# Feed-forward of a vision tower on one core: scales, clamps and the residual addition moved between engines

## The chip, the cores and the metric

The kernel runs on one core of a Trainium2 chip. The metric is the time of one execution on the device in microseconds (us), the median of the runs. The core has five engines that run their own instruction streams in order and meet at semaphores: TensorE (PE, matmuls into the memory PSUM), VectorE (DVE), ScalarE (ACT), GpSimd (POOL) and SyncE (SP, which here issues DMA transfers).

## The reference, cut to what matters

2304 tokens of 256 channels pass a patch embedding, one attention layer over 36 tokens per image, and a feed-forward layer whose three products are quantised ("bitlinear"):

```python
def act_quant(x):
    scale = 127.0 / clip(max(abs(x), axis=-1), EPS, None)      # EPS = 1e-5
    return clip(round(x * scale), -128, 127) / scale
def weight_quant(w):
    scale = 1.0 / clip(mean(abs(w)), EPS, None)
    return clip(round(w * scale), -1, 1) / scale
def bitlinear(x, w):
    return act_quant(x) @ weight_quant(w).T
g = bitlinear(x, w_gate)              # x: layer norm of h, 256 channels
u = bitlinear(x, w_up)                # 1024 channels each
h2 = square(relu(g)) * u
out = h + bitlinear(h2, w_down)       # back to 256 channels
```

## The kernel before, in words

The feed-forward works on 18 tiles of 128 tokens (the partitions). Every engine runs a function `slot(s)` for s = -9 to 19; the slots from -9 to -4 lie between instructions of the last attention groups, those from -3 on run by themselves. Each engine's order inside a slot is written out by hand; waits are on counting semaphores. In slot s the stages of different tiles meet:

- Input side, in pairs of tiles. `pair_at(s, lead)` gives the pair p = (s + lead)/2 where that is whole. Lead 9 (odd slots): TensorE transposes the attention output into PSUM (L970), VectorE adds it to `h` (L1346) and takes mean and variance (L1349, L1355). Lead 8 (even slots): ScalarE makes the square root `std` (L1105), VectorE its reciprocal `rstd` (L1362); GpSimd normalises into `xn` (L1468, leads 8 and 7). Lead 6 (even slots): VectorE takes the largest absolute value `xmax` (L1367), clamps it at EPS against a broadcast column `eps` (L1371, `xabs`), takes the reciprocal (L1373, `xinv`) and multiplies by a broadcast column of 127 (L1377, `xscale`). Lead 5: ScalarE makes the integers `xq` (L1112), and GpSimd the product `unit` = xabs^3 times the weight scales (L1480, L1482, L1484). Lead 4: TensorE transposes `xq` (L957), ScalarE keeps it (L1122).
- Gate: TensorE `project` (L925) for tile s+3 in slot s, ScalarE `relu` (L1099) for tile s+2, GpSimd `square` (L1476) for tile s+2.
- Up: TensorE `project` (L925) for tile s+1, first in its slot, after VectorE has finished the product of tile s.
- VectorE, tile s: product square * up into `act_h` (L1330), maximum `hmax` (L1333), `habs` = max(hmax * unit, EPS) (L1338), reciprocal `hinv` (L1340), `hscale` = hinv * unit * 127 (L1342). Then follow its steps of the pairs (lead 9 or leads 8 and 6).
- Down: ScalarE makes the integers `hq` of tile s (L1128), SP transposes them by DMA into `hqT` (L759), TensorE multiplies tile s-1 at the end of slot s (L990, L991) into one PSUM bank. ScalarE scales the product by `deq` into `down` (L1137), GpSimd adds `down` of tile s-2 to `h` (L1492), SP stores tile s-3 (L764). `deq` is made on GpSimd (L1489). Leftover output products of the attention layer (L871, `late_out`) run on TensorE in slots -3 to 2.

The profile names memory that is used twice by its first name: `xnT_hi` is relu, `xnT_lo` is square, `qt_memory` is act_h, xn, xq or an hq, `qp` is an hq, hqT, xqT or down.

## Time and profile before

| | |
|---|---|
| median of 3 runs | 401.57 us (401.29 to 402.23) |
| profiled execution, own time | 400.8 us |
| its span in the profile | 399.0 us |
| busy over the span | PE 310.1 us, DVE 307.3, ACT 242.2, POOL 134.4 |
| mean granted TensorE clock | 0.915 of full speed |
| feed-forward slots, first product on VectorE to the end | 313.7 to 399.0 us |

A row of the profile in order of time gives start, duration, engine, line, operation, tile written <- tiles read, shapes and, in brackets, idle time in front and what ended it. Of several instructions in one row (x3), the duration runs from the start of the first to the end of the last.

### The profile page before, as it was taken

Reading aid. Unit: us, or ns where it says so; the run is one execution under the profiler, and the core shown is the slowest. Engines: PE = TensorE matmul, PEld = TensorE weight load, DVE = VectorE, ACT = ScalarE, POOL = GpSimd, SP = SyncE. Lnnn points to the kernel's source line nnn. Section 1 sums busy time; section 2 is a strip of 40 time slices with the busy share of each in tenths; the row PEclk is TensorE's granted clock in tenths of the full one; section 3 lists DMA queues with packets and bytes.
Section 4 is the critical chain, followed back from the end, with each engine's and each line's share of the span. In section 5 each row is a group of like instructions: output and inputs, shape, how many; then the busy total and the mean of one; then the engine's idle time right before and its main releaser. Section 6 shows DMA issues by size and latency. Waiting matters only on the chain.

```text
span 399.0 us, 8351 instructions
## 1 busy us (share of the span) xinstructions
PE 310.1 (78%) x3026; PEld 240.7 (60%) x3035; DVE 307.3 (77%) x760; ACT 242.2 (61%) x430; POOL 134.4 (34%) x223
## 2 busy tenths in 40 slices
PE   0799979575845949899898989987777998666863
PEld 0699979454634728587685858855554665333432
DVE  2268997776976697778888887788868689999981
ACT  2165557647272673757658675764764677778762
POOL 0232332130335222202222040221234657887772
PEclk9999999977895866899899998989698999999998
DMA  8957800012220518426174562726061232335344
GB/s 300 364 145 265 290 2 0 2 51 85 60 75 9 124 65 182 133 89 184 62 163 147 148 173 68 184 73 177 21 174 64 75 56 66 81 79 118 82 119 119
DMA packets 69321, 46.60 MB, mean 117 GB/s; under 512 B 43680, under 2 KB 68512, under 8 KB 68768
## 3 DMA queue, kind: packets, MB, share of 16 engines
q1 hardware_dynamic: 68992, 45.97, 40.8%
q8 instruction: 24, 0.39, 0.4%
q10 hardware_dynamic: 288, 0.10, 0.2%
q14 instruction: 17, 0.14, 0.1%
HBM read 13.55 MB, written 2.36 MB: 40 GB/s over the span
## 4 chain that ended last, share of the span: by engine, by line
PE 36%; DVE 21%; ACT 8%; issue 7%; POOL 4%; DMA 3%; ACTq 0%; POOLq 0%; SPq 0%
PE ps L788 11%; PE ps L871 10%; PE ps L813 5%; POOL a L1509 3%; DVE hmax L1333 3%; DVE qt_memory L1330 3%; PE ps L925 3%; PE ps L835 2%; DVE y L1314 2%; DVE total L1281 2%; DVE qp L1231 2%; DMA qp<-qp 2%; PE ps L855 2%; ACT qp L1063 2%; ACT e L1141 2%
## 5 line engine op out<-in xcount | busy, mean ns | idle before, releaser
L871 PE MATMUL ps<-z_memory,ow_hi 128*128 128x288 f16 x288 | 61.6, 302 | 0.1
L1503 POOL TENSOR_TENSOR e<-s,top 128x64 f32<-128x64 f32 (+4 forms) x40 | 18.5, 496 | 112.4 <-DVE top L1274 112.4
L1063 ACT ACTIVATE qp<-ps,qbias 128x288 f16<-128x288 f32 x72 | 35.3, 500 | 31.3 <-PE ps L788 31.1
L1231 DVE SCALAR_TENSOR_TENSOR qp<-ps,qbias,qp 128x288 f16<-128x288 f32 x72 | 35.6, 514 | 19.9 <-ACT qp L1063 19.7
L788 PE MATMUL ps<-xnT_hi,wq_hi 128*128 128x288 f16 x144 | 43.8, 304 | 2.6 <-PEq L124 2.6
L1314 DVE TENSOR_TENSOR y<-ps,y 72x512 f16<-72x512 f32 x56 | 36.5, 682 | 10.1 <-ACT y L1082 10.0
L788 PE MATMUL ps<-xnT_lo,wq_hi 128*128 128x288 f16 x144 | 43.5, 302 | 0.0
L871 PE MATMUL ps<-z_memory,ow_lo 128*128 128x288 f16 x144 | 43.3, 301 | 0.0
L788 PE MATMUL ps<-xnT_hi,wq_lo 128*128 128x288 f16 x144 | 43.3, 300 | 0.0
L855 PE MATMUL ps<-aT,v 108*72 108x512 f16 x64 | 27.7, 453 | 19.7 <-DVE y L1314 14.2
L1476 POOL TENSOR_TENSOR xnT_lo<-xnT_hi 128x1024 f32<-128x1024 f32 x18 | 34.1, 1894 | 22.2 <-ACT xnT_hi L1099 21.7
L1082 ACT CAST y<-ps 72x512 f16<-72x512 f32 x56 | 30.9, 584 | 17.4 <-PE ps L857 17.0
L1509 POOL TENSOR_TENSOR a<-e,rtotal 128x64 f32<-128x64 f32 (+4 forms) x40 | 22.7, 602 | 44.4 <-DVE rtotal L1286 44.4
L871 PEld LDWEIGHTS ps<-z_memory,ow_hi 128*128 128x128 f16 x288 | 28.2, 103 | 13.1 <-issue 3.0
L451 PE MATMUL ps<-tokw_hi,xT_hi 128*128 128x256 f32 x108 | 32.9, 305 | 0.7 <-DVE xT_lo L330 0.7
L813 PE MATMUL ps<-kst,qt_memory 72*128 72x8 f16 (+3 forms) x768 | 21.1, 174 | 14.2 <-DVE qt_memory L1245 14.2
L451 PE MATMUL ps<-tokw_hi,xT_lo 128*128 128x256 f32 x108 | 31.3, 289 | 0.0
L451 PE MATMUL ps<-tokw_lo,xT_hi 128*128 128x256 f32 x108 | 31.3, 289 | 0.0
L813 PEld LDWEIGHTS ps<-kst,qt_memory 72*128 72x128 f16 x768 | 20.8, 99 | 15.5 <-issue 15.2
L925 PE MATMUL ps<-wuT,qp 128*128 128x512 bf16 x67 | 17.5, 378 | 11.6 <-DVE qt_memory L1330 9.6
L436 PE MATMUL ps<-ident,xo 128*128 128x128 f32 x108 | 16.9, 298 | 11.0 <-POOL xo L238 9.4
L855 PEld LDWEIGHTS ps<-aT,v 108*72 108x72 f16 x64 | 8.0, 125 | 28.5 <-DVE y L1314 16.3
(175 smaller groups left out, 840.0 us busy)
## 6 DMA issues: line engine op xcount, KB each, us to landing
qT_memory<-qp SPq DMA_DIRECT2D x72, 144.0 KB
z_memory<-y SPq DMA_DIRECT2D x63, 144.0 KB
xr<-in_x_dram SPq DMA_DIRECT2D x2, 2304.0 KB, 11.4
xr<-in_x_dram SPq DMA_DIRECT2D x2, 1152.0 KB, 8.3
out_dram<-h SPq DMA_DIRECT2D x18, 128.0 KB, 2.0
z_memory<-qT_memory SPq DMA_DIRECT2D x9, 144.0 KB
wd<-in_L_attn_Wd_w_dram SPq DMA_DIRECT2D x2, 576.0 KB
z_memory<-in_L_attn_out_w_dram SPq DMA_DIRECT2D x9, 128.0 KB
```

The costliest lines, as they stand in the source:

```text
L451: mm = pe.matmul(ps[:, 4 + u, 0:C], a[:, u, c, :], wt[:, c, :], start=(c == 0 and n == 0), stop=(c == FC - 1 and n == 2))
L788: mm = pe.matmul(ps[0:m, Q_BANKS[c % 3], 0:GT], w, tokens, start=(n == 0), stop=(n == 3 * KC - 1))
L813: mm = pe.matmul(dst, rows, keys, start=(part == 0), stop=(part == 2))
L855: pe.matmul(ps[0:L, Y_BANKS[i % 3], :].rearrange("p (h j t) -> p j h t", j=NJ, t=T8), v[:, i, :], aT[:, n, b * NJ * P:(b + 1) * NJ * P], s ...
L871: mm = pe.matmul(ps[:, out_bank(g, m), 0:GT], w[:, c, m * P:(m + 1) * P], z[:, g % 2, c, part, :], start=(n == 0), stop=(n == 3 * LC - 1))
L925: mm = pe.matmul(ps[:, banks + half, :], xqT[:, t // 2 % 2, t % 2, kc, :], weights[:, kc, half * 512:(half + 1) * 512], start=(kc == 0), s ...
L1063: nc.scalar.activation(qp[:, c, 0, :].rearrange("p (r w) -> p r w", w=GRID), by_row(ps[:, Q_BANKS[c % 3], 0:GT]), ACT.Identity, bias=qbias ...
L1082: nc.scalar.copy(y_of(g)[:, :, 0, i * TOK:i * TOK + NJ * T8], y_psum(i)).then_inc(y_hi, 1)
L1231: dve.scalar_tensor_tensor(out=qp[:, c, 1, :].rearrange("p (r w) -> p r w", w=GRID), in0=by_row(ps[:, Q_BANKS[c % 3], 0:GT]), scalar=qbias ...
L1314: dve.tensor_tensor(y_of(g)[:, :, 1, i * TOK:i * TOK + NJ * T8], y_psum(i), y_of(g)[:, :, 0, i * TOK:i * TOK + NJ * T8], ALU.subtract).the ...
L1476: pool.tensor_tensor(square[:, s % 2, :], relu[:, s % 2, :], relu[:, s % 2, :], ALU.mult).then_inc(square_done, 1)
L1509: ins = pool.tensor_tensor(seg(a, n), seg(e, n), per_tile(rtotal, n), ALU.mult)
```

## The change

- `hscale` is now the reciprocal alone. VectorE makes `habs` = max(hmax / 127, least), where `least` = EPS / (127 * xabs^3 * weight scales) is new: GpSimd makes its inverse `least_inv` (one more tensor_scalar per pair, `gu_scale` has a second column for it), VectorE the reciprocal (lead 4).
- `xscale` likewise: `xabs` = max(xmax, EPS) / 127, one column per instruction (two tensor_scalar instead of one tensor_tensor), and then the reciprocal. The multiplication by the column `most_whole` and that column are gone.
- `deq` = habs * unit * down weight scale.
- The down product is no longer copied by ScalarE and added by GpSimd. VectorE does both in one scalar_tensor_tensor for tile s-2, behind `hscale` of tile s. `down_kept` becomes `final`, and the down product alternates between PSUM banks 0 and 1.

```diff
-            IS, US, SS = 4, 3, 4
-            IN_BANK, GATE_BANK, UP_BANK, DOWN_BANK = 3, 4, 6, 0
+            IS, US, SS = 3, 4, 3
+            IN_BANK, GATE_BANK, UP_BANK, DOWN_BANKS = 3, 4, 6, (0, 1)
...
                     if tile_in(s - 1):
                         pe.wait_ge(hq_turned[(s - 1) % 2], 16 * ((s + 1) // 2))
-                        if s >= 2:
-                            pe.wait_ge(down_kept, s - 1)
+                        if s >= 3:
+                            pe.wait_ge(final, s - 2)
                         else:
-                            pe.wait_ge(out_kept, 2 * LATE_OUT)
+                            pe.wait_ge(out_kept, 2 * LATE_OUT if s == 1 else 2 * GROUPS - 1)
...
-                    if tile_in(s - 1):
-                        act.wait_ge(down_psum, s)
-                        act.wait_ge(deq_done, s)
-                        if s >= 3:
-                            act.wait_ge(final, s - 2)
-                        nc.scalar.activation(down[:, (s - 1) % 2, :], ps[:, DOWN_BANK, 0:C], ACT.Identity, scale=deq[:, (s - 1) % 2:(s - 1) % 2 + 1]).then_inc(down_kept, 1)
...
                     dve.wait_ge(mean_steps, 3)
-                    dve.tensor_scalar(gu_scale[:, :], gu_scale[:, :], 127.0 ** -3, None, ALU.mult).then_inc(mean_steps, 1)
+                    dve.tensor_scalar(gu_scale[:, 1:2], gu_scale[:, 0:1], 127.0 / EPS, None, ALU.mult).then_inc(mean_steps, 1)
...
-                        dve.wait_ge(unit_steps, US * (s // 2 + 1))
+                        dve.wait_ge(least_done, s // 2 + 1)
                         if s >= 2:
                             dve.wait_ge(deq_done, s - 1)
-                        dve.tensor_scalar(habs[:, s % 2:s % 2 + 1], hmax[:, :], unit[:, s:s + 1], EPS, ALU.mult, ALU.max).then_inc(scale_steps, 1)
+                        dve.tensor_scalar(habs[:, s % 2:s % 2 + 1], hmax[:, :], 1.0 / 127, least[:, s:s + 1], ALU.mult, ALU.max).then_inc(scale_steps, 1)
                         dve.wait_ge(scale_steps, n + 2)
-                        dve.reciprocal(hinv[:, :], habs[:, s % 2:s % 2 + 1]).then_inc(scale_steps, 1)
-                        dve.wait_ge(scale_steps, n + 3)
-                        dve.tensor_scalar(hscale[:, s % 2:s % 2 + 1], hinv[:, :], unit[:, s:s + 1], 127.0, ALU.mult, ALU.mult).then_inc(scale_steps, 1)
+                        if s >= 2:
+                            dve.wait_ge(hq_done, s - 1)
+                        dve.reciprocal(hscale[:, s % 2:s % 2 + 1], habs[:, s % 2:s % 2 + 1]).then_inc(scale_steps, 1)
+                    if tile_in(s - 2):
+                        dve.wait_ge(down_psum, s - 1)
+                        dve.wait_ge(deq_done, s - 1)
+                        dve.scalar_tensor_tensor(out=tile_of(s - 2), in0=ps[:, DOWN_BANKS[s % 2], 0:C], scalar=deq[:, s % 2:s % 2 + 1],
+                                                 in1=tile_of(s - 2), op0=ALU.mult, op1=ALU.add).then_inc(final, 1)
...
-                        dve.tensor_tensor(xabs[:, p % 2, :], xmax[:, :], eps[:, 0:1].to_broadcast([P, 2]), ALU.max).then_inc(in_steps, 1)
+
+                        for i in range(2):
+                            ins = dve.tensor_scalar(xabs[:, p % 2, i:i + 1], xmax[:, i:i + 1], EPS, 1.0 / 127, ALU.max, ALU.mult)
+                        ins.then_inc(in_steps, 1)
                         dve.wait_ge(in_steps, n + 2)
-                        dve.reciprocal(xinv[:, :], xabs[:, p % 2, :]).then_inc(in_steps, 1)
-                        dve.wait_ge(in_steps, n + 3)
                         if p >= 2:
                             dve.wait_ge(xq_done, 2 * (p - 1))
-                        dve.tensor_tensor(xscale[:, p % 2, :], xinv[:, :], most_whole[:, 0:1].to_broadcast([P, 2]), ALU.mult).then_inc(in_steps, 1)
+                        dve.reciprocal(xscale[:, p % 2, :], xabs[:, p % 2, :]).then_inc(in_steps, 1)
+                    p = pair_at(s, 4)
+                    if p is not None:
+                        dve.wait_ge(unit_steps, US * p + 4)
+                        dve.reciprocal(least[:, 2 * p:2 * p + 2], least_inv[:, p % 2, :]).then_inc(least_done, 1)
...
-                        pool.tensor_scalar(unit[:, 2 * p:2 * p + 2], xcube[:, :], gu_scale[:, 0:1], None, ALU.mult).then_inc(unit_steps, 1)
+                        pool.tensor_scalar(unit[:, 2 * p:2 * p + 2], xcube[:, :], gu_scale[:, 0:1], 1.0, ALU.mult, ALU.mult).then_inc(unit_steps, 1)
+                        if p >= 2:
+                            pool.wait_ge(least_done, p - 1)
+                        pool.tensor_scalar(least_inv[:, p % 2, :], xcube[:, :], gu_scale[:, 1:2], 1.0, ALU.mult, ALU.mult).then_inc(unit_steps, 1)
                     if tile_in(s):
                         pool.wait_ge(scale_steps, SS * s + 2)
                         if s >= 2:
-                            pool.wait_ge(down_kept, s - 1)
-                        pool.tensor_scalar(deq[:, s % 2:s % 2 + 1], habs[:, s % 2:s % 2 + 1], wmean[:, 2:3], 1.0 / 127, ALU.mult, ALU.mult).then_inc(deq_done, 1)
-                    if tile_in(s - 2):
-                        pool.wait_ge(down_kept, s - 1)
-                        pool.tensor_tensor(tile_of(s - 2), tile_of(s - 2), down[:, s % 2, :], ALU.add).then_inc(final, 1)
+                            pool.wait_ge(final, s - 1)
+                        pool.tensor_scalar(deq[:, s % 2:s % 2 + 1], habs[:, s % 2:s % 2 + 1], unit[:, s:s + 1], wmean[:, 2:3], ALU.mult, ALU.mult).then_inc(deq_done, 1)
```

## Rows read from the trace of the kernel before

**Rows 1.** The page's first line: span of the profiled execution

```profile
span 399.0 us, 8351 instructions
```

**Rows 2.** Busy time by engine in a stretch: stretch, length, engines, clock, DMA

```profile
327.40:370.30 42.90, 30.96 (x199) 18.59 (x203) 40.93 (x84) 32.17 (x46) 34.57 (x52) 1.00 0.34 80
```

**Rows 3.** VectorE in time, slot 6 to slot 8: start, duration, line, tiles

```profile
344.69 1.19 DVE L1330 TENSOR_TENSOR qt_memory<-xnT_lo,ps 128x1024 f32<-128x1024 f32 x1
...
347.17 0.21 DVE L1338 TENSOR_SCALAR habs<-hmax,unit 128x1 f32<-128x1 f32 x1
347.42 0.16 DVE L1340 RECIPROCAL hinv<-habs 128x1 f32<-128x1 f32 x1
347.62 0.21 DVE L1342 TENSOR_SCALAR hscale<-hinv,unit 128x1 f32<-128x1 f32 x1
347.75 0.15 DVE L1362 RECIPROCAL rstd<-std 128x2 f32<-128x2 f32 x1
347.82 0.67 DVE L1367 TENSOR_REDUCE xmax<-qt_memory 128x2 f32<-128x512 f32 x1
348.52 0.44 DVE L1371 TENSOR_TENSOR xabs<-xmax,eps 128x2 f32<-128x2 f32 x1
349.00 0.17 DVE L1373 RECIPROCAL xinv<-xabs 128x2 f32<-128x2 f32 x1
349.20 0.16 DVE L1377 TENSOR_TENSOR xscale<-xinv,most_whole 128x2 f32<-128x2 f32 x1
349.31 1.22 DVE L1330 TENSOR_TENSOR qt_memory<-xnT_lo,ps 128x1024 f32<-128x1024 f32 x1
...
354.06 1.19 DVE L1330 TENSOR_TENSOR qt_memory<-xnT_lo,ps 128x1024 f32<-128x1024 f32 x1
```

**Rows 4.** L1371 alone, then L1377 alone, slots 4 to 10; GpSimd's square

```profile
331.00:370.30 39.30, 2.23 (x4) 1.00 0.36 84
...
331.00:370.30 39.30, 1.71 (x4) 1.00 0.36 84
...
346.12 1.90 POOL L1476 TENSOR_TENSOR xnT_lo<-xnT_hi 128x1024 f32<-128x1024 f32 x1 [0.65 <-ACT xnT_hi L1099]
```

**Rows 5.** Attention: a scalar_tensor_tensor on VectorE while GpSimd works

```profile
206.52 1.36 DVE L1231 SCALAR_TENSOR_TENSOR qp<-ps,qbias,qp 128x288 f16<-128x288 f32 x3
...
206.68 2.08 POOL L1503 TENSOR_TENSOR e<-s,top 128x64 f32<-128x64 f32 x5 [14.89 <-DVE top L1274]
```

**Rows 6.** ScalarE and TensorE around slots 2 and 3

```profile
325.80 0.47 ACT L1137 ACTIVATE qp<-ps,deq 128x256 f32<-128x256 f32 x1 [1.49 <-PE ps L991]
...
327.33 0.81 PE L925 MATMUL ps<-wgT,qp 128*128 128x512 bf16 x3 [0.48 <-ACT xnT_hi L1099]
...
332.24 0.60 PE L970 MATMUL ps<-ident,outT 128*128 128x128 f32 x4
```

**Rows 7.** VectorE in time, first instruction of slots 12, 13, 15 and 17

```profile
370.32 1.21 DVE L1330 TENSOR_TENSOR qt_memory<-xnT_lo,ps 128x1024 f32<-128x1024 f32 x1
...
373.39 1.21 DVE L1330 TENSOR_TENSOR qt_memory<-xnT_lo,ps 128x1024 f32<-128x1024 f32 x1
...
380.17 1.22 DVE L1330 TENSOR_TENSOR qt_memory<-xnT_lo,ps 128x1024 f32<-128x1024 f32 x1 [0.41 <-PE ps L925]
...
387.00 1.22 DVE L1330 TENSOR_TENSOR qt_memory<-xnT_lo,ps 128x1024 f32<-128x1024 f32 x1
```

**Rows 8.** The last tile through VectorE, ScalarE, TensorE, ScalarE, GpSimd

```profile
389.95 0.21 DVE L1342 TENSOR_SCALAR hscale<-hinv,unit 128x1 f32<-128x1 f32 x1
...
390.36 1.23 ACT L1128 ACTIVATE qp<-qt_memory,magic,hscale 128x1024 f16<-128x1024 f32 x1
...
394.40 1.05 PE L990 MATMUL ps<-wdT,qp 128*128 128x256 f16 x8 [1.94 <-DMA qp<-qp]
...
395.59 0.47 ACT L1137 ACTIVATE qp<-ps,deq 128x256 f32<-128x256 f32 x1 [2.62 <-PE ps L991]
...
396.14 0.72 POOL L1492 TENSOR_TENSOR h<-h,qp 128x256 f32<-128x256 f32 x1 [2.37 <-ACT qp L1137]
```

More of the change, by code:

```diff
@@ L514, in vit_tower @@
             xqT = after_moves[:, I:I + 4 * C].bitcast(BF16).rearrange("p (b i k t) -> p b i k t", b=2, i=2, k=KC)
-            down = after_moves[:, I + 4 * C:I + 8 * C].bitcast(F32).rearrange("p (b c) -> p b c", b=2)
             stats = sb("stats3", [P, 2, 6], F32, two)
@@ L524, in vit_tower @@
             xcube = sb("xcube", [P, 2], F32, two)
-            xinv = sb("xinv", [P, 2], F32, two)
             xscale = sb("xscale", [P, 2, 2], F32, two)
             unit = sb("unit", [P, TILES], F32, two)
+            least_inv = sb("least_inv", [P, 2, 2], F32, two)
+            least = sb("least", [P, TILES], F32, two)
             hmax = sb("hmax", [P, 1], F32, two)
             habs = sb("habs", [P, 2], F32, two)
-            hinv = sb("hinv", [P, 1], F32, two)
             hscale = sb("hscale", [P, 2], F32, two)
@@ L587, in vit_tower @@
             unit_steps = sem("unit_steps")
+            least_done = sem("least_done")
             xq_done = sem("xq_done")
@@ L1296, in weight_scales @@
                     dve.reciprocal(wscale[:, :], wmean[:, :]).then_inc(mean_steps, 1)
-                    dve.scalar_tensor_tensor(out=gu_scale[:, :], in0=wmean[:, 0:1], scalar=wmean[:, 0:1], in1=wmean[:, 1:2],
+                    dve.scalar_tensor_tensor(out=gu_scale[:, 0:1], in0=wmean[:, 0:1], scalar=wmean[:, 0:1], in1=wmean[:, 1:2],
                                              op0=ALU.mult, op1=ALU.mult).then_inc(mean_steps, 1)
                     dve.wait_ge(mean_steps, 3)
-                    dve.tensor_scalar(gu_scale[:, :], gu_scale[:, :], 127.0 ** -3, None, ALU.mult).then_inc(mean_steps, 1)
+                    dve.tensor_scalar(gu_scale[:, 1:2], gu_scale[:, 0:1], 127.0 / EPS, None, ALU.mult).then_inc(mean_steps, 1)
                 def clip_weights(n):
@@ L1518, in _ @@
                     slot(n)
-                pool.wait_ge(down_kept, TILES)
+                pool.wait_ge(final, TILES)
 _INS = ['x', 'L0_tok_W', 'L0_attn_latent_w', 'L0_attn_latent_b', 'L0_attn_Wd_w', 'L0_attn_Wd_b', 'L0_attn_out_w',
```

13 lines of the change are left out of this document (5 added, 8 removed).

## The prediction

> **What bounds the kernel now.** I read the page first, then busy time by stretch, then each engine in order of time from the last attention group to the end. The span is 399.0 us and the execution's own time 400.8 us, so 1.8 us lies around the span [rows 1]; the three timed runs have a median of 401.57 us, 0.77 us above the profiled one. The edits touch the feed-forward slots, which start near 313 us. From 327.4 to 370.3 us VectorE is busy 40.93 of 42.90 us, ScalarE 32.17, GpSimd 34.57, TensorE 30.96 [rows 2]: here VectorE sets the pace, and the reader is to see that its instructions follow each other with gaps of hundredths of a microsecond [rows 3]. So in this stretch an instruction more or less on VectorE counts by its start-to-start distance, and work taken from ScalarE and GpSimd counts only through what it holds up. Slot 6 takes 349.31 - 344.69 = 4.62 us, slot 7 takes 4.75 us [rows 3]; the product and its maximum are 2.48 us of each (344.69 to 347.17).
>
> **A tile's scale.** Before, the reciprocal starts at 347.42, the product that makes hscale at 347.62, and the next instruction at 347.75 [rows 3]: 0.20 + 0.13 = 0.33 us. The change leaves the reciprocal alone, and an instruction that doesn't need its result can follow 0.07 us after its start, as xmax (347.82) does after rstd (347.75) [rows 3]. That takes away 0.26 us per tile.
>
> **The residual on VectorE.** No PSUM times scalar plus SBUF of 256 columns is in the trace. The nearest row has the same form with 288 columns. From xmax (512 columns in 0.67 us) and the product (1024 in 1.22 us) a column costs 1.07 ns; one column alone costs 0.16 us, 0.21 with a scalar from memory [rows 3]. So 256 columns last 0.275 + 0.21 = 0.48 us and 288 last 0.52. Three of the latter in a row take 1.36 us [rows 5], so one starts (1.36 - 0.52)/2 = 0.42 us after another, and with 32 columns fewer 0.39 us. Bounds: 0.30 (the columns alone) and 0.53 (nothing overlaps). I take 0.39, because the near row is of this form. Per tile the sum is -0.26 + 0.39 = +0.13 us: by itself this part makes VectorE longer. In slots 4 to 11 that is 8 x 0.13 = +1.04 us.
>
> Does GpSimd hold it up? It reads one SBUF tensor, and the three in rows 5 lie over GpSimd's five subtractions (206.68 to 208.76) with their distances unchanged. I put nothing.
>
> **The clamps.** L1371 needs 0.16 us when nothing is in its way (as L1377 at 349.20 does), but starts at 348.52 and ends at 348.96, just behind GpSimd's queue: the four L1371 of slots 4 to 10 take 2.23 us in place of 0.64, and the four L1377 1.71 in place of 0.64 [rows 4]. Both read two SBUF tensors while GpSimd squares or adds. Their excess is 1.59 + 1.07 = 2.66 us, on the engine that sets the pace. L1377 disappears. L1371 becomes two tensor_scalars of one column. L1338 at 347.17 is a one-column tensor_scalar inside GpSimd's square (346.12 to 348.02) and takes its 0.21 us [rows 3, 4]. So I take the whole 2.66 us as gone; the other bound is that the first clamp still waits and 1.59 us stay.
> Unblocked, the old chain costs 0.51 us from the start of L1371: its 0.16 us and the gap of 0.04 at 348.96, then 0.20 (349.00 to 349.20) and 0.11 (to 349.31) [rows 3]. The new one costs 0.07 to the second clamp, 0.20 to the reciprocal, 0.07 to the added `least` reciprocal and 0.11 on: 0.45. That is -0.06 x 4 = -0.24 us. `least` waits for GpSimd's work of the slot before and stands at the end of its own slot, about 4.6 us on [rows 3], so it does not stall.
> The Trainium skill, in "VectorE: DVE Perf Modes", section "Mode 2×_2P — use both read ports for one tensor", speaks against the edit: a tensor_scalar from SBUF to SBUF may take both read ports, for which, by "SBUF — State Buffer", section "Who interferes with whom", it and GpSimd exclude each other. If this reached one column, the sum would be 1.59 us worse; L1338 above, which has one source too, shows no such wait.
>
> **GpSimd and ScalarE.** GpSimd gains `least_inv` of two columns once per pair and loses an addition of 256 columns, 0.72 us, per tile [rows 8]; the new one is surely shorter than one of the two that go; ScalarE loses a copy of 0.47 us per tile. What hides GpSimd's new one is its own free time, 8.3 us of 42.9 [rows 2]; without that, it would delay the square by less than 0.72 us per pair. New wait on GpSimd: deq(s) needs `final`, the VectorE pass of slot s; normalise and the next square queue behind it. That pass ends about 0.5 us after hscale, when the square of the slot still runs [rows 3, 4], so nothing is added. On TensorE the down product waits for a pass of the slot before, and it has two banks: no wait. SP's output store follows `final`, which comes a slot ahead of its place; its queue gains nothing.
>
> **Entry (slots 2 and 3).** ScalarE idles 1.49 us until the down product, copies it at 325.80, and only then makes relu; TensorE idles 0.48 us for that relu before the gate at 327.33 [rows 6]. With the copy gone, that wait goes. VectorE is then ready earlier still, but slot 3 needs the transposes that TensorE ran at 332.24 [rows 6]; they come at least 0.48 us earlier. I take -0.6 us (0.48 for TensorE, and a tenth because VectorE came to them late).
>
> **Tail.** From slot 12 on no xmax is left. Slots 12 to 16 take 387.00 - 370.32 = 16.68 us, though a slot without a wait takes 373.39 - 370.32 = 3.07 [rows 7]; the rest are stalls such as the 0.41 us at 380.17, TensorE being late because relu sat behind the down copy. New: 5 x (3.07 + 0.13) + 0.07 for the last `least` = 16.07, -0.61 us. What is late next is the loop through hscale, hq 1.24, transposing DMA, down product 1.15, up product about 1: with 394.40 - 391.59 = 2.8 us for the DMA [rows 8] it is 6.2 to 6.3 us, against 2 x 3.20 = 6.4 us in which VectorE needs it. Just enough.
>
> **End.** hscale of the last tile ends 0.25 us earlier (390.16 to 389.91); hq followed the copy of another tile and started 0.20 us after hscale; copy and addition took 395.59 to 396.86, 1.27 us, and one pass of 0.48 us that starts some 0.04 later makes -0.75 [rows 8].
>
> **Sum:** +1.04 - 2.66 - 0.24 - 0.60 - 0.61 - 0.25 - 0.20 - 0.75 = -4.27 us. Span 394.7, the execution's own time 396.5, and from the median of 401.57 it is 397.3 us.
>
> **The rivals.**
> 1. The clamps still wait for GpSimd: for it, L1371 does; against it, L1338. 397.3 + 1.6 = 398.9 us. Chance 0.10.
> 2. The pass costs its upper bound, 0.53 us: 14 slots (4 to 17) x 0.14 = +2.0, 399.3 us. Rows 5 speak against it. Chance 0.10. Both together eat the gain, +3.6, 400.9 us, and the change does nothing that can be measured: 0.06.
> 3. More than I sum: the pass at 0.30 us (14 x 0.09 = 1.3 less), 396.0 us, or slot 3 not bound by TensorE. Chance 0.08.
> 4. Slower. VectorE is in order, and in slot s it now waits for the down product of tile s-2, with xmax, the clamps and the next product behind it. From hscale to the end of that product are 0.04 + 1.24 + 2.8 + 1.15 = 5.2 us, and VectorE comes to the pass 2 x 3.2 - 0.1 = 6.3 us later, so there is 1.1 us of slack. If the transposes land 1.6 us later than in rows 8, each of 14 slots stalls 0.5 us: +7.0, 404.3 us. It decides from a stall of 5.1/14 = 0.36 us per slot on. Rows 7 show stalls of this size in the old order, but for TensorE and relu. Chance 0.06.
> The forecast has 0.60. Its own range is 396.3 to 398.3 us.
>
> **Chances.** A difference of 0.2%, 0.8 us, is about what a measurement of this kernel can tell. Under 400.8: the forecast, rivals 1 and 2 alone, and 3, 0.88; I put 0.86. Same: 0.07. Slower: 0.07. The range reaches from rival 3 to beyond rival 2: 395.9 to 400.0 us.
>
> **What would show it.** No row of the feed-forward on VectorE above its unblocked duration (clamps 0.16 to 0.21 us each); slots with xmax near 4.4 us and without near 4.9; the new pass at 0.48 us with no idle time in front, but for the last two tiles; gate of slot 2 without its wait; VectorE's product in slot 17 at about 384 us. Clamps of 0.3 us or more would show rival 1, idle time in front of the pass, released by the down product, rival 4. The prediction is wrong if VectorE isn't what sets the pace once the blocked instructions are gone.

## The result, and the profile after the change

| | before | after |
|---|---|---|
| median of the timed runs | 401.94 us (400.91 to 403.51, 20 runs) | 399.98 us (397.99 to 402.39, 20 runs) |
| ratio after / before | | 0.9948, interval 0.9933 to 0.9962 |
| profiled execution: own time, span, mean TensorE clock | 400.8, 399.0, 0.915 | 400.97, 398.9, 0.904 |

The change makes the kernel faster by 0.52%, about 2.1 us. The forecast was 4.27 us. The sign was right, the size was twice what came. 399.98 us lies at the upper edge of the stated range (395.9 to 400.0) and outside the forecast's own (396.3 to 398.3). The two profiled spans are equal within 0.1 us, so two single traces don't show the gain; it has to be read by stretch.

VectorE in time, slot 6 to slot 8 of the kernel after (start, duration, line, tiles), beside [rows 3]:

```profile
344.58 1.19 DVE L1321 TENSOR_TENSOR qt_memory<-xnT_lo,ps 128x1024 f32<-128x1024 f32 x1
...
347.31 0.16 DVE L1333 RECIPROCAL hscale<-habs 128x1 f32<-128x1 f32 x1
347.39 0.48 DVE L1337 SCALAR_TENSOR_TENSOR h<-ps,deq,h 128x256 f32<-128x256 f32 x1
347.79 0.16 DVE L1358 RECIPROCAL rstd<-std 128x2 f32<-128x2 f32 x1
347.86 0.67 DVE L1363 TENSOR_REDUCE xmax<-qt_memory 128x2 f32<-128x512 f32 x1
348.56 0.22 DVE L1369 TENSOR_SCALAR xabs<-xmax 128x1 f32<-128x1 f32 x2
348.81 0.17 DVE L1374 RECIPROCAL xscale<-xabs 128x2 f32<-128x2 f32 x1
348.89 0.15 DVE L1378 RECIPROCAL least<-least_inv 128x2 f32<-128x2 f32 x1
348.95 1.20 DVE L1321 TENSOR_TENSOR qt_memory<-xnT_lo,ps 128x1024 f32<-128x1024 f32 x1
...
353.84 1.19 DVE L1321 TENSOR_TENSOR qt_memory<-xnT_lo,ps 128x1024 f32<-128x1024 f32 x1
```

The reader is to see the pass of 0.48 us with the next instruction 0.40 us behind its start (347.39 to 347.79), both clamps in 0.22 us where one took 0.44, and slots of 4.37 and 4.89 us where the forecast had 4.4 and 4.9. Busy time by stretch, beside [rows 2] (stretch, length, then PE, PEld, DVE, ACT, POOL, clock, DMA share, GB/s):

```profile
327.40:370.30 42.90, 32.87 (x215) 19.80 (x217) 40.32 (x93) 29.70 (x39) 30.51 (x52) 1.00 0.37 80
390.20:399.00 8.80, 4.20 (x18) 2.38 (x18) 0.97 (x2) 0.77 (x1) 0.34 (x1) 0.51 0.39 105
```

The same last stretch of the kernel before:

```profile
390.20:399.00 8.80, 2.31 (x18) 1.60 (x18) 0.00 (x0) 2.34 (x4) 2.40 (x4) 0.81 0.42 116
```

ScalarE and GpSimd are relieved and VectorE stays the engine that sets the pace. But in the last 8.8 us the same 18 matmul instructions now take 4.20 us instead of 2.31, at a granted clock of 0.51 of full instead of 0.81. The chain that ended last, in order of time, of the kernel after, from the last tile's hq on:

```profile
389.73 1.25 ACT qp L1125
390.98 0.02 issue
391.00 3.08 DMA qp<-qp
394.08 0.05 issue
394.13 1.89 PE ps L987 x8
396.02 0.23 PE ps L988
396.24 0.03 issue
396.27 0.48 DVE h L1337
```

In [rows 8] the down product starts 4.04 us after hq (390.36 to 394.40) and takes 1.05 us with its offset's matmul ending 1.15 after the start; here it is 4.40 us and 2.10. The third new thing stands in the tail. TensorE, then VectorE, of the kernel after, around slot 12 and 13:

```profile
374.98 1.05 PE L987 MATMUL ps<-wdT,qp 128*128 128x256 f16 x8 [2.44 <-DMA qp<-qp]
```

```profile
372.38 1.20 DVE L1321 TENSOR_TENSOR qt_memory<-xnT_lo,ps 128x1024 f32<-128x1024 f32 x1
...
376.17 0.48 DVE L1337 SCALAR_TENSOR_TENSOR h<-ps,deq,h 128x256 f32<-128x256 f32 x1 [0.89 <-PE ps L988]
377.09 1.22 DVE L1321 TENSOR_TENSOR qt_memory<-xnT_lo,ps 128x1024 f32<-128x1024 f32 x1 [0.43 <-PE ps L922]
```

The transposing DMA of tile 11 was issued at 370.06 and its down product starts at 374.98, 4.92 us later where its neighbours show 3.1. VectorE stands 0.89 us before the pass and 0.43 before the product behind it. Slot 13 takes 4.71 us instead of 3.22.

With the starts of the products as marks (slot 4, 12 and 17), the two profiled executions, and the repeated trace of e1 below, divide like this:

| stretch | before | after | e1 | forecast |
|---|---|---|---|---|
| start to first `y` of the last attention group | 293.01 | 294.56 (+1.55) | 294.90 (+1.89) | 0 |
| from there to the product of slot 4 (entry) | 41.75 | 40.76 (-0.99) | 40.78 (-0.97) | -0.60 |
| slots 4 to 11 | 35.56 | 33.75 (-1.81) | 33.75 (-1.81) | -1.86 |
| slots 12 to 16 | 16.68 | 17.72 (+1.04) | 16.21 (-0.47) | -0.61 |
| product of slot 17 to the end | 12.0 | 12.1 (+0.1) | 12.1 (+0.1) | -1.20 |

Three things are to be explained: the end, which gives nothing; the late DMA; and the first stretch, which the change hardly touches and which is over 1.5 us later.

### The profile page after: what moved, and what is told of

It is laid out like the page before. It is cut to its first block, busy times and chain, and to the rows that moved or that the text cites. A ratio compares the mean times of both kernels' runs of the same rounds, so it can differ in the third digit from the quotient of the medians.

```text
span 398.9 us, 8348 instructions
## 1 busy us (share of the span) xinstructions
PE 312.2 (78%) x3026; PEld 242.2 (61%) x3035; DVE 305.3 (77%) x768; ACT 234.3 (59%) x412; POOL 125.0 (31%) x214
## 4 chain that ended last, share of the span: by engine, by line
PE 37%; DVE 21%; ACT 8%; issue 7%; POOL 4%; DMA 3%; DVEq 0%; SPq 0%; POOLq 0%
PE ps L785 11%; PE ps L868 11%; PE ps L810 5%; DVE hmax L1324 4%; DVE qt_memory L1321 4%; POOL a L1510 3%; PE ps L922 3%; PE ps L832 2%; DVE total L1272 2%; DVE qp L1222 2%; PE ps L852 2%; DMA qp<-qp 2%; ACT qp L1060 2%; DVE y L1305 2%; ACT e L1132 2%
## 5 line engine op out<-in xcount | busy, mean ns | idle before, releaser
L852 PE MATMUL ps<-aT,v 108*72 108x512 f16 x64 | 27.6, 452 | 19.6 <-DVE y L1305 14.1
L987 PE MATMUL ps<-wdT,qp 128*128 128x256 f16 x144 | 20.4, 289 | 9.1 <-DMA qp<-qp 5.3
```

The source lines that it names most:

```text
L852: pe.matmul(ps[0:L, Y_BANKS[i % 3], :].rearrange("p (h j t) -> p j h t", j=NJ, t=T8), v[:, i, :], aT[:, n, b * NJ * P:(b + 1) * NJ * P], s ...
```

## The experiments

The kernel before ran beside each of them. "Gain" is the ratio's distance from 1, times the time of before.

| label | median (runs) | before | ratio, interval | gain |
|---|---|---|---|---|
| e1 changed kernel again | 400.13 (12) | 402.25 | 0.9966, 0.9948 to 0.9984 | 1.4 |
| e9 changed kernel, third time | 400.17 (11) | 401.71 | 0.9959, 0.9940 to 0.9979 | 1.6 |
| e2 kernel before again | 401.96 (12) | 402.25 | 0.9994, 0.9975 to 1.0013 | 0.2 |
| e3 TensorE filled | 398.31 (6) | 402.25 | 0.9914, 0.9889 to 0.9939 | 3.5 |
| e10 TensorE filled, again | 398.59 (6) | 401.71 | 0.9912, 0.9882 to 0.9941 | 3.5 |
| e7 before, TensorE filled | 402.12 (12) | 402.43 | 0.9996, 0.9968 to 1.0023 | 0.2 |
| e13 filled in slots 17 and 18 | 399.69 (6) | 403.04 | 0.9920, 0.9896 to 0.9943 | 3.2 |
| e14 filled from slot 12 on | 400.87 (12) | 403.04 | 0.9957, 0.9940 to 0.9974 | 1.7 |
| e4 pass one slot later | 399.93 (11) | 402.25 | 0.9942, 0.9924 to 0.9961 | 2.3 |
| e11 later and filled | 397.81 (6) | 401.71 | 0.9899, 0.9872 to 0.9927 | 4.1 |
| e5 chains only | 401.48 (12) | 402.43 | 0.9966, 0.9938 to 0.9994 | 1.4 |
| e12 chains only, filled | 399.72 (12) | 401.71 | 0.9947, 0.9925 to 0.9969 | 2.1 |
| e6 pass only | 403.02 (12) | 402.43 | 1.0010, 0.9982 to 1.0037 | -0.4 |
| e8 one clamp of two columns | 399.92 (12) | 402.43 | 0.9936, 0.9909 to 0.9963 | 2.6 |
| e15 start as before | 398.63 (6) | 403.04 | 0.9898, 0.9863 to 0.9933 | 4.1 |
| e16 start as before, again | 398.21 (6) | 402.68 | 0.9899, 0.9855 to 0.9942 | 4.1 |
| e17 before, tile moved | 402.36 (12) | 402.68 | 0.9993, 0.9966 to 1.0021 | 0.3 |
| e18 all together | 398.13 (6) | 402.68 | 0.9884, 0.9842 to 0.9927 | 4.7 |

### The two kernels once more (e1, e9, e2)

No edit; e1 and e9 are the changed kernel, e2 the kernel before.

> The changed kernel itself, once more, for a second trace beside a second set of timed runs. The first trace has two things that the sum did not hold: the transposing DMA of tile 11 landed 4.9 us after its issue where others took 2.8 to 3.1, and VectorE stood 0.89 us in front of the new pass in slot 13 and 0.43 us after it; and the last two down products ran at half the clock, 1.89 us in place of 1.05. Theory A (the late landing and the clock are chance, each in some executions only): this trace differs in at least one of them; the ratio to the kernel before stays at 0.993 to 0.997. Theory B (both are a result of the change): both are there again, in the same slots. Against either: a first stage that is longer by 1.5 us in the first trace is chance, and the first product of attention after it starts within 0.5 us of the kernel before's here.

> The changed kernel a third time, beside its filled form on the same chip. If the lower clock at the end belongs to the change, the last down product takes 1.89 us again, as in its two traces so far and in those of the two variants with the pass; ratio to the kernel before 0.994 to 0.997. If it is chance with even odds, a trace with 1.05 us is as likely as not.

> The kernel before, once more, as a control: ratio 1.000 within 0.002. Its trace tells how long the transposing DMAs of the down side take from issue to the down product in an order that has no pass behind them, and whether its last down products ever run at half the clock. Theory A: landings of 4 us and more and products of 1.9 us are found here too in one of the two traces, or could be; theory B: none, all landings 2.7 to 3.5 us and all down products 1.05 us, as in its first trace.

TensorE's last two down products in e1:

```profile
389.70 1.05 PE L987 MATMUL ps<-wdT,qp 128*128 128x256 f16 x8 [2.06 <-DMA qp<-qt_memory]
...
392.95 1.89 PE L987 MATMUL ps<-wdT,qp 128*128 128x256 f16 x8 [2.05 <-DMA qp<-qp]
```

The last product took 1.89 us again, and again in e9. The late DMA did not come back in either: slots 13 to 16 are 3.22 to 3.23 us in e1. In e2, the old code shows both: a landing of 3.79 us (tile 11) with a slot of 4.26 us in place of 3.20, and at the end

```profile
394.21 1.89 PE L990 MATMUL ps<-wdT,qp 128*128 128x256 f16 x8 [1.36 <-DMA qp<-qt_memory]
...
397.30 1.89 PE L990 MATMUL ps<-wdT,qp 128*128 128x256 f16 x8 [0.99 <-DMA qp<-qp]
```

So a late landing is chance in both kernels. In the four traces that have one at tile 11 (e2, after, e3, e16) slots 12 to 16 are 0.9 to 1.5 us longer than without. The +1.04 in the table's column of after is that chance; e1 has -0.47. The first stretch of e1, which I had expected near that of before, is 1.89 us longer again. A last product at half clock is possible in the old code too; whether it is usual there is the question of e7. The product of slot 4 stands at 336.63 in e2 and at 334.76 in the first trace of the same code, so the first stretch alone varies by 1.9 us between executions.

The three traces of the changed kernel are not all there is to go by, as each timed run has its mean granted clock on record. It is at most 0.909 in all 43 runs of the changed kernel; in 47 of 130 runs of the kernel before it is 0.914 or 0.915, and in 11 of the 18 filled runs below (e3, e10, e13) 0.914 to 0.918. A mean doesn't say where the clock was lost, but the fill touches the end alone. So the changed kernel loses it at the end in its runs too, and not by the chance of three traces.

### Filling TensorE's idle time at the end (e3, e10, e7, e13, e14)

Products whose result nothing reads are put before the down product, while TensorE waits for its DMA.

```diff
+            FILLED = {15: 5, 16: 5, 17: 5, 18: 5}
...
+                    if s in FILLED:
+                        for _ in range(FILLED[s]):
+                            pe.matmul(ps[:, 2, :], ident16[:, :], wdT[:, 0:2, :], start=True, stop=True)
                     if tile_in(s - 1):
                         pe.wait_ge(hq_turned[(s - 1) % 2], 16 * ((s + 1) // 2))
```

e3 and e10 are this on the changed kernel, e7 on the kernel before; e13 has `{17: 5, 18: 5}`, and e14 `{12: 3, 13: 3, 14: 3, 15: 5, 16: 5, 17: 5, 18: 5}`.

> The changed kernel with five more matmuls of 512 columns on TensorE, into a PSUM bank that nobody reads, in front of the down product in each of slots 15 to 18, where TensorE waits for the DMA anyway. Nothing else is changed. Theory C (the lower clock at the end costs about 0.99 us: 0.84 for the product and 0.15 for the closing matmul): the last down products take 1.05 us again and the time falls by 0.8 to 1.0 us, ratio to the kernel before 0.992 to 0.993. Rival (the clock at the end costs nothing that a timed run sees, since it is high in most executions): within 0.2 us of the changed kernel. A third way: the fill delays the down product, and the time rises.

> The changed kernel with the five extra matmuls in slots 15 to 18, once more: its first six runs were 0.45% below those of the unchanged form, with an interval too wide to weigh the term. Theory C (the fall of the clock costs 0.99 us in this kernel): all down products at 1.05 us, and 0.8 to 1.2 us below the changed kernel, ratio to the kernel before 0.991 to 0.993. Rival (the first six were lucky): within 0.4 us of the changed kernel.

> The kernel before with the same five matmuls of 512 columns ahead of the down product in each of slots 15 to 18. Its two traces differ: the last two down products took 1.05 us in one and 1.89 in the other. Theory C1 (the clock at the end falls in most executions of either kernel): it gains 0.8 to 2 us here too, ratio 0.995 to 0.998, and the lower clock is no part of the missing gain. Theory C2 (the change makes it fall more often, because TensorE has more idle time ahead of the last products): within 0.4 us of the kernel before.

> The changed kernel with the five extra matmuls in slots 17 and 18 only. Theory G (only the last down product's clock matters, and the fall comes after slot 16): as good as filling slots 15 to 18, 1.6 us below the changed kernel, last product 1.05 us. Rival (the fall has its cause in slots 15 and 16, where TensorE is busy little already): the last products stay at 1.89 us and the time is within 0.5 us of the changed kernel, or above it, since the extra matmuls then run at half the clock in front of the last product.

> The changed kernel with three extra matmuls in each of slots 12 to 14 and five in each of slots 15 to 18. If in some executions the clock falls ahead of slot 15, this is 0.3 to 0.8 us below the form with slots 15 to 18 (ratio to the kernel before 0.988 to 0.990). If not, it is the same, or up to 0.6 us above it, because three matmuls, 0.64 us, stand in front of the down product of slots 12 to 14, where TensorE has 0.5 us to spare.

TensorE at the end of e3:

```profile
391.85 1.05 PE L991 MATMUL ps<-wdT,qp 128*128 128x256 f16 x8 [0.98 <-DMA qp<-qt_memory]
...
392.84 1.24 PE L983 MATMUL ps<-wdT,ident 128*128 128x512 f16 x5
395.10 1.05 PE L991 MATMUL ps<-wdT,qp 128*128 128x256 f16 x8 [1.02 <-DMA qp<-qp]
```

The five products lie in the wait (2.07 us in the kernel after, 0.98 here with the fill), and the down products are back at 1.05 us. From the product of slot 17 to the end it is 11.13 us in e3 against 12.1. The kernel gains 3.5 us over before, twice (e3, e10). The same fill gives the kernel before nothing that can be measured: 0.9996, though its interval (0.9968 to 1.0023) would hide a gain of up to 1.3 us. Without a fill the last down product took 1.89 us in all seven traces of the changed kernel and its unfilled variants (after, e1, e9, e4, e8, e15, e16) and in one of three of the old code (e2, not the first trace or e17). So the fall of the clock costs the changed kernel about 1 us that it usually doesn't cost the old one: shown by the fill for the changed kernel, and by the traces and the clocks of the runs, more than by e7, for the old one. Beside the changed kernel on the same chip, e3 is 1.8 us faster than e1 and e10 1.6 us faster than e9. With six filled runs each, spread over 3.3 and 2.4 us, this is not shown to be more than the 1 us of one product. Filling the last two slots alone (e13) is nearly as good, with all down products at 1.05 us. Filling from slot 12 on (e14) is not: there the last down product starts 4.16 us after its DMA's issue and takes 1.89 us all the same, and its 12 runs lie with those of the changed kernel. So this fill didn't keep the clock behind a DMA that came late, in one trace.

### The pass one slot later (e4, e11)

`final` for tile s-3 in slot s, with three PSUM banks and three columns of `deq`, so that VectorE never reaches the pass before its down product. e11 has the fill of e3 as well, in another bank.

```diff
-                    if tile_in(s - 2):
-                        dve.wait_ge(down_psum, s - 1)
-                        dve.wait_ge(deq_done, s - 1)
+                    if tile_in(s - 3):
+                        dve.wait_ge(down_psum, s - 2)
+                        dve.wait_ge(deq_done, s - 2)
```

> The changed kernel with the VectorE pass for tile s-3 in slot s in place of tile s-2, three PSUM banks and three columns of deq. It gives a late transposing DMA one more slot, 3.2 us, before VectorE stands at the down product. Theory D (head of line: VectorE waiting in front of the pass is what loses the time when a landing is late): no idle time in front of the pass in slots 3 to 17, and the time falls by 0.5 to 1.4 us against the changed kernel on the average of its runs, and its spread becomes smaller. Rival (the late landing holds TensorE's queue, so the up product of the next tile comes late and VectorE waits for that instead): the idle time moves from the pass to the product of the slot after, and the time is within 0.3 us of the changed kernel.

> The changed kernel with the pass one slot later and the extra matmuls, both. The pass one slot later gave nothing by itself in timed runs, so: as the filled form within 0.4 us. If the two add up in executions with a late landing, 0.5 us less than the filled form.

In e4 the pass has no idle time in front in slots 3 to 17, so the edit does what it should. The kernel's ratio, 0.9942, is that of the changed kernel (0.9948, 0.9966, 0.9959). VectorE's order is not where the gain went, as far as the runs can tell; the trace itself has no late landing behind slot 2, so what the new order does to one isn't seen. The last down product took 1.89 us here too. With the fill, e11 is no more than 0.6 us better than e3 and e10, less than their intervals.

### Each half alone (e5, e6, e12)

e5 has the shorter chains and the clamps, with the copy left on ScalarE and the addition on GpSimd; e12 is e5 with the fill. e6 has the old chains and clamps, and the residual in one pass. The core of e6 against the kernel before:

```diff
+                    if tile_in(s - 2):
+                        dve.wait_ge(down_psum, s - 1)
+                        dve.wait_ge(deq_done, s - 1)
+                        dve.scalar_tensor_tensor(out=tile_of(s - 2), in0=ps[:, DOWN_BANKS[s % 2], 0:C], scalar=deq[:, s % 2:s % 2 + 1],
+                                                 in1=tile_of(s - 2), op0=ALU.mult, op1=ALU.add).then_inc(final, 1)
...
-                    if tile_in(s - 2):
-                        pool.wait_ge(down_kept, s - 1)
-                        pool.tensor_tensor(tile_of(s - 2), tile_of(s - 2), down[:, s % 2, :], ALU.add).then_inc(final, 1)
```

> The changed kernel with the residual as before: ScalarE scales and copies the down product, GpSimd adds it; the shorter chains and the one-column clamps stay. By the terms of the prediction: 8 x -0.26 for the shorter scale, -0.24 and -2.66 for the clamps, two tail slots x -0.26, -0.25 at the end, together -5.9 us, ratio to the kernel before 0.985, and so faster than the whole change. Rival: with VectorE shorter the wait goes to ScalarE, whose relu stands behind the down copy and whose down copy stands behind the transposing DMA; then slots take 3.5 us and more wherever VectorE needs less, and the gain is 2.5 to 3.5 us, ratio 0.991 to 0.994.

> The kernel before with the VectorE pass alone (two PSUM banks, no copy on ScalarE, no addition on GpSimd); the scale chains and the clamps are those of before. By the terms of the prediction: 8 x +0.39 for the pass, -1.07 because no addition is in the way of L1377, -0.6 at the entry, 5 x (3.07 + 0.39) = 17.3 against 16.68 in the tail, -0.95 at the end: +1.1 us, ratio 1.003. The clamps (L1371 of before) stay above 0.16 us where GpSimd squares. Rival: the pass frees more than it costs, because GpSimd and ScalarE are out of the way, and the ratio is 0.997 or less.

> Shorter chains and one-column clamps with the residual left on ScalarE and GpSimd, plus the extra matmuls in slots 15 to 18. In its trace without them, from the first y of the last group to the product of slot 17 it took 90.25 us against 90.7 for the whole change, and lost it after that: 14.1 us to the end in place of 12.0, with down products of 1.5 to 1.7 us. Theory F (the end was lost to the clock alone): with the clock kept the end takes 12.0 us, 102.2 us in all against 101.8 for the filled form of the change, ratio 0.991 to 0.993. Rival (relu behind the down copy holds TensorE, whatever the clock): 13 us and more at the end, ratio 0.995 or more.

My number for e5 was missed by far: slots 4 to 11 took 31.55 us, 4.0 less than before, but the whole gains only 1.4 us. VectorE, then ScalarE, in the tail of e5 show why:

```profile
375.65 1.22 DVE L1329 TENSOR_TENSOR qt_memory<-xnT_lo,ps 128x1024 f32<-128x1024 f32 x1 [1.01 <-PE ps L924]
379.23 1.22 DVE L1329 TENSOR_TENSOR qt_memory<-xnT_lo,ps 128x1024 f32<-128x1024 f32 x1 [0.65 <-PE ps L924]
382.81 1.22 DVE L1329 TENSOR_TENSOR qt_memory<-xnT_lo,ps 128x1024 f32<-128x1024 f32 x1 [0.65 <-PE ps L924]
```

```profile
378.31 0.47 ACT L1136 ACTIVATE qp<-ps,deq 128x256 f32<-128x256 f32 x1 [1.06 <-PE ps L990]
378.68 1.02 ACT L1098 ACTIVATE xnT_hi<-ps 128x1024 f32<-128x1024 f32 x1
```

ScalarE waits 1.06 us for the down product, copies it and only then makes relu, TensorE's up product waits for relu, and VectorE for that one: 3.58 us per slot, where it would need 2.9. A VectorE that is faster only waits longer. And the last three down products took 1.73, 1.52 and 1.61 us, 14.1 us from the product of slot 17 to the end. In e12 the end is 12.7 us with every down product at 1.05 us; the copy and the addition are still in it. Its ratio, 0.9947, and its end lie between what the two theories had, so the clock is part of what e5 lost, and ScalarE's order the rest.

e5 also shows what the new clamp does by itself, since GpSimd has its old work there. All four pairs of clamps of slots 4 to 10 fall into a square and none waits. VectorE and GpSimd in slot 6 of e5:

```profile
348.36 1.90 POOL L1480 TENSOR_TENSOR xnT_lo<-xnT_hi 128x1024 f32<-128x1024 f32 x1
...
349.52 0.22 DVE L1372 TENSOR_SCALAR xabs<-xmax 128x1 f32<-128x1 f32 x2
```

In e6 slots 4 to 11 took 36.19 us, +0.63 us; +2.05 was expected. The clamps are the old ones, and this is VectorE at two of them:

```profile
307.93 0.99 DVE L1368 TENSOR_TENSOR xabs<-xmax,eps 128x2 f32<-128x2 f32 x1
...
348.20 0.19 DVE L1368 TENSOR_TENSOR xabs<-xmax,eps 128x2 f32<-128x2 f32 x1
```

The clamp can still be held up (0.99 us at 307.93, inside GpSimd's square of 307.01 to 308.90), but in slots 4 to 10 it never is, 0.16 to 0.19 us. The square of slot 6 runs from 345.31 to 347.20, and the clamp, now behind the pass, starts at 348.20. In the kernel before it was the addition that lay there (the clamp of [rows 3] ends at 348.96):

```profile
348.22 0.73 POOL L1492 TENSOR_TENSOR h<-h,qp 128x256 f32<-128x256 f32 x1
```

Of the 2.66 us, 1.6 us were spent before the end of such an addition and 1.0 us before the end of a square. So the block goes by either half of the change, by the form in e5 and by GpSimd's lost addition in e6, and can be gained once only. The pass costs 8 x 0.39 = 3.12 us in these slots; less 2.57 us of block that is +0.55, for +0.63 measured. That is why the halves don't add up in slots 4 to 11, where they gain 4.0 and -0.6 us alone and 1.8 together. For the whole kernel it is the other way round: 1.4 and -0.4 us alone, and about 2 together, because the pass takes away the copy for which e5 waits in the tail. The last down product took 1.89 us in e6 and 1.61 in e5, so a lower clock at the end was met with either half, in one trace each.

### One clamp of two columns (e8)

```diff
-                        for i in range(2):
-                            ins = dve.tensor_scalar(xabs[:, p % 2, i:i + 1], xmax[:, i:i + 1], EPS, 1.0 / 127, ALU.max, ALU.mult)
-                        ins.then_inc(in_steps, 1)
+                        dve.tensor_scalar(xabs[:, p % 2, :], xmax[:, :], EPS, 1.0 / 127, ALU.max, ALU.mult).then_inc(in_steps, 1)
```

> The changed kernel with one tensor_scalar of two columns in place of two of one column for the clamp. Theory E (a tensor_scalar of two columns can use both read ports and then waits for GpSimd): L1369 takes 0.16 us where GpSimd is idle and up to 1 us behind its square, as L1371 did before; time 0.5 to 1.6 us above the changed kernel. Rival (only an instruction with two SBUF tensors waits): 0.16 us each time, and 5 x 0.07 us less than the changed kernel.

VectorE in e8, the clamp that falls into GpSimd's square (307.96 to 309.85) and the next one:

```profile
308.88 1.00 DVE L1368 TENSOR_SCALAR xabs<-xmax 128x2 f32<-128x2 f32 x1
...
318.62 0.17 DVE L1368 TENSOR_SCALAR xabs<-xmax 128x2 f32<-128x2 f32 x1
```

In the kernel after, the two clamps of one column at the same place, inside the square of 308.09 to 309.98:

```profile
309.01 0.22 DVE L1369 TENSOR_SCALAR xabs<-xmax 128x1 f32<-128x1 f32 x2
```

With two columns a tensor_scalar waits 0.8 us for GpSimd's square to end, with one column it doesn't. The wait of two columns is seen once, at a place where VectorE waits anyway; in slots 4 to 10 of e8 and of the changed kernel the clamp doesn't meet the square. One column inside a square is seen in e5 above as well. The time is that of the changed kernel or a little better. Clamping a column at a time is right in its reason and buys nothing measurable here, after the addition has left GpSimd.

### The beginning of the program (e15, e16, e17)

The change removes the tile `most_whole` and its memset, and makes `gu_scale` two columns wide. e15 and e16 are the changed kernel with both as they were, and the new column as a tile of its own behind all others. e17 is the kernel before with `most_whole` allocated behind `gu_scale`, and not an instruction changed.

```diff
+        most_whole = sb("most_whole", [P, 1], F32)
...
-        gu_scale = sb("gu_scale", [P, 2], F32)
+        gu_scale = sb("gu_scale", [P, 1], F32)
...
+                dve.memset(most_whole[:, :], 127.0).then_inc(memsets, 1)
...
+            gu_least = sb("gu_least", [P, 1], F32, two)
```

> The changed kernel with the tile most_whole, its memset and the one-column gu_scale kept as before (the new column lies behind all others), so that everything ahead of the feed-forward is as in the kernel before. Theory H (the longer first stage is chance): ratio to the kernel before 0.994 to 0.997, as for the changed kernel; its trace may have either first stage. Theory I (tiles or memsets did it): first product of the last group near 293 us, and 1 us below the changed kernel, ratio 0.992 to 0.994.

> The changed kernel with the tiles and memsets of before ahead of the feed-forward, once more. Theory I (the place of the small tiles, or the memset, costs the changed kernel about 2 us, in the first stage and in the landings of odd tiles): ratio to the kernel before 0.987 to 0.992, odd landings 2.78 us. Rival (the six runs were lucky): 0.994 to 0.997.

> The kernel before with one tile, most_whole, allocated behind gu_scale in place of ahead of magic16, so that the tiles between lie 4 bytes per partition lower, as in the changed kernel. No instruction is changed. Theory I1 (the place alone does it): ratio 1.003 to 1.007, odd landings 3.10 us, first xT_lo after 14.0 us. Theory I2 (it is not the place but the missing memset or something in the instruction streams): ratio 0.998 to 1.002 and odd landings 2.78 us.

e15 and e16 lie 4.1 us below the kernel before, though the feed-forward is the same instruction for instruction. That this equals the forecast is no support for its sum. From the issue of the transposing DMA of tile 17, an odd one, to its down product it takes 2.77 to 2.79 us in before, e2, e6, e7, e15, e16, e17 and e18, and 3.1 us in the changed kernel, e1, e3, e4, e8 and e9. At the end this is worth 0.3 us: 11.8 us from the product of slot 17 on, in e15 and in e16, with the last product of both at 1.89 us. TensorE's last product in e16:

```profile
393.44 1.89 PE L990 MATMUL ps<-wdT,qp 128*128 128x256 f16 x8 [0.81 <-DMA qp<-qp]
```

In slots 4 to 11 it is taken back: 34.01 and 34.00 us in e15 and e16 for 33.75. The medians, 398.63 and 398.21 us, lie 1.4 to 2.0 us below those of the changed kernel (399.98, 400.13, 400.17), and the ratios touch (0.9933 at the least for the one, 0.9933 and 0.9942 at the most for the others). But these are twelve runs, the changed kernel never ran on that chip, and some of the difference is the draw of the clock: among runs with the same mean clock (0.905, or 0.908 to 0.909) e15 and e16 together are 0.8 to 1.0 us faster. I can't place the gain in a stretch. Theory I of e15 wanted the first `y` of the last group near 293 us; it came at 295.07 and 294.18. Single traces of e15 and e16 have the product of slot 4 at 334.21 and 335.00 us, against 335.32, 335.68 and 336.27 for the changed kernel and 334.76, 336.63 for the one before. e17 rules out the simplest cause, the place of the tiles between the two: with them 4 bytes away the landing stays at 2.78 us and the time at 0.9993. What stays for the landings is the missing memset, the two-column `gu_scale`, or both together; this is open, and so is how much time goes with it.

The longer first stretch of the table, +1.55 and +1.89 us, is another matter. As far as single traces can tell, it goes with the granted clock from 45 to 60 us and not with the code: the trace of before has 1.00 there, those of the changed kernel 0.89 to 0.90. With traces of one level side by side, the product of slot 4 comes at 336.63 and 337.30 us in the old code (e2, e7, 0.89) and at 335.32 to 336.27 in the changed kernel; at 1.00 it comes at 334.76 and 334.71 (before, e17) and at 334.04 in e11, whose start is the changed one. Both times the changed code is ahead by about the 1 us of the entry.

### All together (e18)

The start as before, the pass one slot later, and the fill.

> The changed kernel with the tiles and memsets of before, the pass one slot later and the extra matmuls in slots 15 to 18. If the gains add (tiles -2.5 us against the changed kernel, fill and later pass -2.2 us): ratio to the kernel before 0.983 to 0.987. If the fill and the tiles mend the same thing, 0.989.

0.9884 is the best ratio measured, 398.13 us, its trace with a span of 394.4 us and down products at 1.05 us. It is what was expected if the fill and the start don't add up (0.989). Its interval overlaps those of e11, e15 and e16, so it is not shown to beat them, but it beats the changed kernel (0.9948, up to 0.9962) as well as the one before.

## Where the prediction was right and where it failed

**VectorE as the bound: right.** The slots with and without xmax were forecast at 4.4 and 4.9 us and took 4.37 and 4.89; slots 4 to 11 gained 1.81 us for 1.86.

**The pass: right.** 0.48 us, start to start 0.40 for 0.39, from the near row in [rows 5]. Rival 2 is out.

**The clamps: the size was right, the reason half of it.** No clamp was held up and the 2.66 us of block in [rows 4] are gone. In the changed kernel no clamp of slots 4 to 10 meets a square, so its trace alone doesn't decide on rival 1; e5, where they meet, does, and it is out. But e6 showed that taking the addition off GpSimd removes the block alone. The prediction gave the whole to the new form of the clamp.

**ScalarE, GpSimd and the entry: right, with a larger gain.** TensorE, then VectorE, of the kernel after in slots 2 and 3:

```profile
328.10 0.81 PE L922 MATMUL ps<-wgT,qp 128*128 128x512 bf16 x3
```

```profile
332.35 0.48 DVE L1337 SCALAR_TENSOR_TENSOR h<-ps,deq,h 128x256 f32<-128x256 f32 x1 [0.24 <-PE ps L988]
333.65 0.69 DVE L1342 TENSOR_TENSOR h<-h,ps 128x512 f32<-128x512 f32 x1 [0.81 <-PE ps L967]
335.32 1.19 DVE L1321 TENSOR_TENSOR qt_memory<-xnT_lo,ps 128x1024 f32<-128x1024 f32 x1
```

The gate's wait of 0.48 us in [rows 6] is gone, and VectorE still waits 0.81 us for the transposes, so slot 3 is bound by TensorE as forecast. The entry gained 0.98 us for 0.60.

**The tail: right where no DMA is late.** -0.47 us for -0.61 in e1. The loop of 6.2 us against 6.4 us was called just enough; it is, with 3.1 us for the DMA in place of 2.8. At 4.9 us VectorE does stop before the pass, 0.89 us: rival 4's mechanism, once, not in each slot. e4, which removes it, gained nothing that can be measured.

**The end: this step failed.** It is the step that cost the forecast most. The prediction wrote that "one pass of 0.48 us that starts some 0.04 later makes -0.75", and took -0.25 and -0.20 with it, 1.20 us in all. Those three came: hq starts 2.94 us after the product of slot 17 for 3.36 (-0.42), and the pass ends 0.52 us after the down product for 1.31 (-0.79). What the step left out is what lies between them. It took TensorE's 1.15 us and the 2.8 us of the DMA from [rows 8] as fixed. The down product and its offset took 2.10 us (+0.95) and its start came 4.40 us after hq's for 4.04 (+0.36). -0.42 + 0.36 + 0.95 - 0.79 = +0.10, as in the table. The fill of e3 and e10 gives the 1 us of TensorE back; in e7 none was seen to give. The page showed the clock as a row of tenths, and [rows 2] as 1.00 in the stretch that I looked at; the last stretch, at 0.81, I had not read.

**Why TensorE is slower there.** Argued, not shown in each link: the tail's slots are as long as VectorE needs, 3.2 us, and TensorE now stands idle for 1.2 to 2.1 us before each of the last down products (kernel after and e1). In the kernel before the last gaps are as long, 1.90, 1.35 and 1.94 us, and yet the product stays at 1.05 us there. The gap alone doesn't decide it. From 380 to 390 us TensorE is also less busy, 5.5 and 5.4 us for 6.1, and no run separates the two. That matmuls in the gaps cure it is what e3, e10 and e13 show.

**What the sum never had.** From the last attention group on e1 gained 3.2 us of the forecast 4.27 (1.3 lost at the end, 0.1 in the tail, 0.4 more at the entry). The runs gained 1.4 to 2.1. The rest lies ahead of the feed-forward or in late landings, and its cause stays open. The medians of e15 and e16 point at the removed tile and memset or the wider `gu_scale`, edits that the prediction costed at nothing without naming them, but of this only the 0.3 us of the last landing (3.1 for 2.8 us) is seen in a trace.

**The range.** It holds 399.98 us by luck: it was drawn out to 400.0 for rivals 1 and 2, and neither happened.

## What to carry to other kernels

When work leaves an engine near the end of a kernel, read TensorE's granted clock in the last microseconds and not only in the stretch that is full: a last product that takes 1.89 us in place of 1.05 eats a saving of 0.75. Ask of a stall which of several edits would each remove it, since it can be gained once only; here offloading GpSimd freed VectorE's instructions with two SBUF inputs without touching them. And don't put the edits far from the loop at nothing unseen, a removed memset among them: run the change with the beginning left as it was. Where single executions differ by 2 us in their first stretch, compare traces from a mark behind it.

## What the runs showed of the hardware that I had not expected

- TensorE's down product takes 1.05 us at the full clock of 2.4 GHz and 1.89 us at the level of 1.2 GHz. In the changed kernel's three traces the last one is always the slow one; with matmuls in front that nothing reads it is 1.05 us in e3, e10 and e13, but 1.89 us in e14, behind a late DMA.
- The first stretch differs between executions of the same code. From 45 to 60 us the granted clock is 1.00 in the trace of before and 0.89 in that of after:

```profile
45.00:60.00 15.00, 12.46 (x95) 12.21 (x94) 12.86 (x36) 7.75 (x17) 4.61 (x7) 0.89 0.20 77
```

- Both values occur with either start of the program: 1.00 in five of the eight traces that have the old one, and in two of the twelve that have the changed one (0.89 to 0.92 in the others). Whether the change shifts these odds is open. In the four traces that have the old code up to there, the product of slot 4 stands at 334.7 and 334.8 us with 1.00 and at 336.6 and 337.3 us with 0.89.
- One transposing DMA of the same size lands in 2.7 or 3.1 us by the program (odd tiles), and now and then later: that of tile 1 in 3.4 to 5.5 us in 17 of 20 traces, that of tile 11 in 3.8 to 4.9 us in four.
- A one-column tensor_scalar from SBUF to SBUF runs inside GpSimd's square, a two-column one waits 0.8 us for its end (e8). The Trainium skill says in "VectorE: DVE Perf Modes", section "Mode 2×_2P — use both read ports for one tensor", that such a tensor_scalar may take both ports. For two columns the wait in e8 agrees; the 18 clamps of one column in the kernel after took 0.14 to 0.16 us each, and no clamp of e5 waited inside a square.
